# Gates of a gated graph layer: scale-and-bias passes on ScalarE and one product per pair on GpSimd

## What was changed

ScalarE makes both shares of a pair from the tanh: 1-g into a buffer of its own (`rest`) and g in place. The buffers of `rest` are taken from tiles that are not in use then: `mixed` and `expo` at place 0, two tiles of `stage_adj` later. GpSimd keeps the product. In layer 0 ScalarE makes all four pairs after the last tanh; in layer 2 three of them between the tiles. At place 1 the inverse deviation of pair 2 of the graph before moves ahead of the fourth pair's product.

```diff
@@ -257,6 +257,7 @@
         act_xt_hi = signal("act_xt_hi", turned_counts)
         act_f_hi = signal("act_f_hi", f_counts)
         act_gate = signal("act_gate", gated(T))
+        act_shares = signal("act_shares", gated(PAIRS))
         act_relu = signal("act_relu", gated(PAIRS))
         act_exp = signal("act_exp", gated(PAIRS))
         act_x = signal("act_x", every(PAIRS))
@@ -283,8 +284,6 @@
         pool_norm = signal("pool_norm", {0: PAIRS})
         pool_plain_shifted = signal("pool_plain_shifted", {CHAIN: 1})
         pool_gate = signal("pool_gate", gated(PAIRS))
-        pool_rest = signal("pool_rest", gated(PAIRS))
-        pool_kept = signal("pool_kept", gated(PAIRS))
         pool_h = signal("pool_h", {CHAIN: PAIRS})
         pool_side = signal("pool_side", {CHAIN: PAIRS, LAST: PAIRS})
         pool_var = signal("pool_var", every(PAIRS))
@@ -297,6 +296,11 @@
 
         def f_buffer(step, stage):
             return (step.place + stage) % 2
+
+        def rest(step, u):
+            if step.place == 0:
+                return (mixed, expo)[u // 2][:, u % 2]
+            return stage_adj[:, 2 + u // 2, (u % 2) * 2 * D:(u % 2 + 1) * 2 * D].rearrange("p (t d) -> p t d", d=D)
 
         def product_number(step, stage, t):
             return sum(products_in(layer) * T for layer, _ in ORDER[:step.place]) + stage * T + t
@@ -757,8 +761,18 @@
                 nc.scalar.activation(gate[:, t, :], gate[:, t, :], ACT.Tanh, scale=0.5).then_inc(act_gate.sem, 1)
 
 
+            def shares(step, u):
+                act.wait_ge(act_gate.sem, act_gate.at(step, 2 * u + 2))
+                nc.scalar.activation(rest(step, u), pair(gate, u), ACT.Copy, scale=-0.5, bias=0.5)
+                nc.scalar.activation(pair(gate, u), pair(gate, u), ACT.Copy, scale=0.5,
+                                     bias=0.5).then_inc(act_shares.sem, 1)
+
+
             def exponential(step, u):
                 act.wait_ge(dve_mix.sem, dve_mix.at(step, u + 1))
+                if step.place == 0 and u < 2:
+
+                    act.wait_ge(pool_gate.sem, pool_gate.at(step, u + 3))
                 nc.scalar.activation(expo[:, u % 2], mixed[:, u % 2], ACT.Relu, scale=-1.0).then_inc(act_relu.sem, 1)
                 act.wait_ge(act_relu.sem, act_relu.at(step, u + 1))
                 nc.scalar.activation(expo[:, u % 2], expo[:, u % 2], ACT.Exp, scale=-1.0).then_inc(act_exp.sem, 1)
@@ -826,6 +840,8 @@
                             turned(step, u)
                     if step.gated and t >= 1:
                         tanh(step, t - 1)
+                    if step.gated and step.layer and t in (2, 4, 6):
+                        shares(step, t // 2 - 1)
                     if before is not None:
                         if before.gated and t == (1 if step.gated else 5):
                             exponential(before, PAIRS - 1)
@@ -833,6 +849,8 @@
                             normalise(before, 1 + normalise_places(step).index(t))
                 if step.gated:
                     tanh(step, T - 1)
+                    for u in range(PAIRS - 1 if step.layer else 0, PAIRS):
+                        shares(step, u)
                 if step.layer == 0:
                     end_sums(step)
                 if before is not None and not step.gated:
@@ -1202,15 +1220,8 @@
                 nc.gpsimd.tensor_tensor(at, at, minus_half[:, :], ALU.pow)
 
             def gates(step, u):
-                pool.wait_ge(act_gate.sem, act_gate.at(step, 2 * u + 2))
-                pool.sem_inc(waits_apart, 1)
-                nc.gpsimd.tensor_scalar(pair(gate, u), pair(gate, u), -0.5, 0.5, ALU.mult,
-                                        ALU.add).then_inc(pool_rest.sem, 1)
-                pool.wait_ge(pool_rest.sem, pool_rest.at(step, u + 1))
-                nc.gpsimd.tensor_tensor(pair(side, u), pair(side, u), pair(gate, u), ALU.mult).then_inc(pool_kept.sem, 1)
-                pool.wait_ge(pool_kept.sem, pool_kept.at(step, u + 1))
-                nc.gpsimd.tensor_scalar(pair(gate, u), pair(gate, u), -1.0, 1.0, ALU.mult,
-                                        ALU.add).then_inc(pool_gate.sem, 1)
+                pool.wait_ge(act_shares.sem, act_shares.at(step, u + 1))
+                nc.gpsimd.tensor_tensor(pair(side, u), pair(side, u), rest(step, u), ALU.mult).then_inc(pool_gate.sem, 1)
 
 
             def inverse_deviation(step, u):
@@ -1297,8 +1308,8 @@
                 if step.layer == 0:
                     for u in range(PAIRS):
                         gates(step, u)
-                if step.place == 1:
-                    inverse_deviation(before, 2)
+                        if step.place == 1 and u == 2:
+                            inverse_deviation(before, 2)
                 if step.place == 0:
                     load_second(0)
                 if step.place == 1:
```

## The computation

```python
in_degrees = jnp.sum(jnp.abs(adj), axis=-1)
norm = ((in_degrees + 1e-06) ** (-0.5))[..., None]
f_hom = jnp.einsum('bnd,de->bne', x, theta) * norm
f_hom = jnp.einsum('bnm,bmd->bnd', adj, f_hom) * norm
f_het = jnp.einsum('bnd,de->bne', x, W_h)
gate = jax.nn.sigmoid(jnp.einsum('bnd,de->bne', x, W_t) + b_t)
out = jax.nn.elu(gate * f_hom + (1.0 - gate) * f_het)
...
x = _layernorm(x + out, axis=-1)
```

## The kernel as it stood

| | before |
|---|---|
| time, median of 3 runs | 323.08 us (322.97 to 323.37) |
| profiled execution | 325.52 us, span of the slowest core 323.7 us, of the others 319.0 to 322.4 us |
| PE (TensorE matmul) busy | 295.3 us, 91% |
| DVE (VectorE) busy | 216.8 us, 67% |
| ACT (ScalarE) busy | 151.2 us, 47% |
| POOL (GpSimd) busy | 145.4 us, 45% |
| chain that ended last | PE 54%, DVE 15%, DMA 12%, POOL 8%, issue 5%, ACT 3% |

### Its profile

How to read it: one execution, slowest core, us unless ns; L and a number is a source line. 1 busy time by engine, 2 the same in 40 slices (tenths; PEclk the granted TensorE clock), 3 DMA queues, 4 the chain that set the end, 5 groups by cost and what they waited for, 6 DMA issues and landing times.

```text
span 323.7 us, 5782 instructions; the slowest of 8 cores (319.0 to 323.7 us)
## 1 busy us (share of the span) xinstructions
PE 295.3 (91%) x2116; PEld 276.5 (85%) x2116; DVE 216.8 (67%) x473; ACT 151.2 (47%) x327; POOL 145.4 (45%) x246
## 2 busy tenths in 40 slices
PE   2699699889878999999999999999999999989990
PEld 1588599668878999999999999989998999778990
DVE  0579179967899756448874545784697649964463
ACT  2579239873185343203433311375266834543332
POOL 0146926439927810003970000549332952876633
PEclk9999989999999999999999999999999999999997
DMA  7999999952000000000000000000000000000042
GB/s 193 255 346 320 303 338 323 296 172 102 0 3 1 2 0 2 2 0 2 1 2 0 2 0 2 0 3 1 0 2 1 2 0 2 1 0 2 0 163 101
DMA packets 6846, 23.86 MB, mean 74 GB/s; under 512 B 672, under 2 KB 1056, under 8 KB 6560
## 3 DMA queue, kind: packets, MB, share of 16 engines
q1 hardware_dynamic: 4608, 15.08, 14.7%
q0 software_dynamic: 2208, 8.39, 8.7%
HBM read 21.37 MB, written 2.10 MB: 72 GB/s over the span
## 4 chain that ended last, share of the span: by engine, by line
PE 54%; DVE 15%; DMA 12%; POOL 8%; issue 5%; ACT 3%; SPq 2%; DVEq 0%; POOLq 0%; ACTq 0%
PE product_ps L557 32%; DMA stage_adj<-in_adj_rows 7%; PE x_ps L490 6%; PE product_ps L607 6%; DMA adj<-in_adj_t 5%; DVE y L1065 2%; PE product_ps L490 2%; PE product_ps L504 2%; PE logit_ps L504 2%; POOL side L1210 2%; DVE y L1061 2%; PE turn_ps L447 2%; DVE mixed L1032 1%; PE x_ps L627 1%; DVE xt_lo L953 1%
## 5 line engine op out<-in xcount | busy, mean ns | idle before, releaser
L557 PE MATMUL product_ps<-f_hi,adj 128*128 128x256 f32 x640 | 159.2, 289 | 5.2 <-DMA adj<-in_adj_t 2.4
L557 PE MATMUL product_ps<-f_lo,adj 128*128 128x256 f32 x640 | 156.1, 284 | 0.0
L557 PEld LDWEIGHTS product_ps<-f_hi,adj 128*128 128x128 f32 x640 | 123.5, 193 | 7.2 <-issue 2.8
L557 PEld LDWEIGHTS product_ps<-f_lo,adj 128*128 128x128 f32 x640 | 123.7, 193 | 0.0
L1220 POOL TENSOR_SCALAR rstd<-mean_var 128x2 f32<-128x2 f32 x32 | 9.0, 280 | 127.5 <-DVE mean_var L1084 126.6
L771 ACT ACTIVATE x<-y,shift,rstd 128x256 f32<-128x256 f32 x63 | 34.6, 597 | 50.5 <-POOL shift L1226 50.5
L681 ACT ACTIVATE xt_hi<-turn_ps 128x512 fp32r<-128x512 f32 x24 | 14.1, 596 | 51.2 <-PE turn_ps L447 51.2
L997 DVE SCALAR_TENSOR_TENSOR f_lo<-product_ps,norms,f_hi 128x256 fp32r<-128x256 f32 x40 | 19.2, 480 | 25.2 <-ACT f_hi L855 25.1
L855 ACT ACTIVATE f_hi<-product_ps,norms 128x256 fp32r<-128x256 f32 x32 | 14.5, 473 | 34.8 <-PE product_ps L557 34.8
L1011 DVE SCALAR_TENSOR_TENSOR side<-product_ps,norms,side 128x256 f32<-128x256 f32 x48 | 22.6, 474 | 9.7 <-PE product_ps L557 9.7
L490 PE MATMUL x_ps<-w_hi,xt_hi 128*128 128x512 f32 (+1 forms) x64 | 24.8, 388 | 3.8 <-DVE w_lo L1090 3.4
(11 more groups left out here) (122 smaller groups left out, 596.3 us busy)
## 6 DMA issues: line engine op xcount, KB each, us to landing
stage_adj<-in_adj_rows SPq DMA_DIRECT2D x16, 512.0 KB, 10.9
adj<-in_adj_t POOLq DMA_DIRECT2D x8, 512.0 KB, 9.1
adj<-in_adj_t POOLq DMA_DIRECT2D x2, 2048.0 KB, 15.9
x<-in_x SPq DMA_DIRECT2D x4, 512.0 KB, 7.7
stage_adj<-in_weights SPq DMA_DIRECT2D x1, 1024.0 KB, 4.9
out<-x SPq DMA_DIRECT2D x1, 1024.0 KB, 4.0
out<-x SPq DMA_DIRECT2D x3, 256.0 KB, 2.2
gate<-in_weights SPq DMA_DIRECT2D x1, 512.0 KB, 7.2
```

The lines of the kernel that those rows point to most:

```text
L557: last = nc.tensor.matmul(product_bank(step, stage, t), block, f, start=(m == 0 and part is f_hi), stop=(m == T - 1 and part is f_lo))
```

## Timing with the edit

Change in run time: -0.93%.

| | before | after |
|---|---|---|
| time, median | 323.23 us (322.97 to 323.39, 4 runs) | 320.36 us (320.19 to 320.54, 4 runs) |
| ratio | | 0.9907, 95% interval 0.9889 to 0.9924 |
| DVE / ACT / POOL busy | 216.8 / 151.2 / 145.4 us | 215.7 / 168.2 / 123.4 us |

A forecast was written before the change was run, and what follows sets the result against it. The prediction put the bound at layer 0's second graph, where TensorE idles 3.5 us: the 1.10 us wait and another 1 us of stretched passes go, VectorE is then full, 2 us come back, giving 321.1 us (319.3 to 323.0).

The forecast's parts named there:

- The step that bounds the kernel: Layer 0, second graph: TensorE idles, working 10.47 of 14 us, behind VectorE, which waits for ScalarE behind GpSimd's late shift.
- The wait of 1.10 us: Layer 0, second graph: VectorE's wait for ScalarE, held by GpSimd's late shift, goes entirely.
- The stretched passes: Layer 0, second graph: VectorE's 0.70 us pass took 1.67 us beside GpSimd; less GpSimd work wins another 1 us.
- an earlier shift: Layer 0, second graph: the first shift, put ahead of the fourth product, comes near 83 us instead of 87.4 us.
- Layer 2 and the first graph: Nothing won: the first graph waits for its adjacency anyway, and in layer 2 TensorE never idles.
- the way to a slower kernel: Layer 2, second graph: copies add 3.7 us to ScalarE; 1 us stalls in two steps give 324.1 us; slower 0.11.

## Afterwards

### Why the prediction was right, and which term of it was too small

The prediction was 321.1 us, with 319.3 to 323.0 us; measured are 320.36 us against 323.23 us, 2.9 us won where 2 us were forecast.

**The main cause.** In layer 0 of the second graph, taking two of GpSimd's three passes from each pair frees VectorE in two ways. The shift that GpSimd makes for the layer norm of the graph before reaches ScalarE 7.85 instead of 11.59 us after the last tanh (some 7 us were expected), so VectorE no longer waits 1.10 us for the tile that ScalarE normalises and TensorE turns. And VectorE's passes over two SBUF tiles are no longer stretched by GpSimd's large passes: 0.69 us each in place of 1.04, 1.09 and 1.67 us, 1.74 us in all. The two sum to 2.84 of the 2.93 us by which VectorE's way, from its first read of this step's products to its first low part of the next (the stage), became shorter, and TensorE, which waits for VectorE here, loses 0.97 us where it lost 3.46. Both costs are shown by themselves. With the copies made but the inverse deviation left behind the fourth product, VectorE waited for no turned tile, one sum pass took 1.57 us in place of 0.69 us, and the stage was 0.9 us longer than with the whole change. With the same long pass and the shift held back by small passes to 11.4 us after the tanh, VectorE waited 1.81 us, the stage was another 1.9 us longer, and the kernel took 0.9996 times the time before (0.9973 to 1.002). With one shift moved ahead but all twelve passes kept, it took 0.9972 times (0.9951 to 0.9994): the wait moved to the next turned tile, 1.24 us, and 1.07 us of the 1.74 us remained.

**The step that bounds the kernel** was put at this stage, TensorE idle for 3.5 of 14 us and VectorE short of nothing but ScalarE and time. That held: with the change made everywhere except at this step the kernel took 1.001 times the time before (0.999 to 1.003).

**The wait of 1.10 us** was to go because the shift comes early. It went.

**The stretched passes** were the term that was mis-sized. The prediction counted on 1 us with less than half of GpSimd's work left (by its rows a pair keeps 1.29 of 2.53 us, just over half); it was 1.74 us, all that there was on the path, because GpSimd's remaining large passes no longer met VectorE's long ones where VectorE was the last. The first three products still stretch one pass, to 1.68 us at 74.62 us, but VectorE then still waits 0.55 us for TensorE. The fourth product would stretch another: with the inverse deviation left behind it, the sum pass took 1.57 us in place of 0.69 us and the stage 0.9 us more. So the prediction took the moved inverse deviation for an earlier shift only, where it is worth 0.9 us by what runs beside VectorE. With 1.74 us in place of 1 us beside the 1.10 us, the sum would have been 2.8 us, and the time 320.2 us.

**Layer 2 and the first graph** were put at nothing, and the way to a slower kernel ran through ScalarE's load there. A pair's copies took some 0.63 us each and ScalarE was busy 14.87 instead of 13.45 us of 18, but TensorE stayed at 18.00 of 18 us there.

**Which passes are stretched.** The sum of two SBUF tiles took 1.57 us beside a product of GpSimd (with the copies made and the order left) and 0.69 us without, while two reads of PSUM, each with one SBUF tile, at 80.59 us of the kernel before ran in 0.88 us for both beside a product that GpSimd began at 80.01 us (0.85 us for the next two), and a statistics pass of one input took 0.43 us at 85.29 us beside GpSimd's last pass. The Trainium skill, SBUF — State Buffer, section "Who interferes with whom", says that a VectorE instruction with two SBUF inputs contends with a GpSimd instruction that reads SBUF, and one with at most one such input, outside certain modes, does not. The trace agrees with that. GpSimd is held up too: before the change, a pass that takes 0.62 us took 1.05 us at 81.96 us, begun behind VectorE's sum pass. This fits a further sentence of that section of the Trainium skill, that issue order decides who blocks.

### What to carry to other kernels

Before work is taken from an engine that is not the bottleneck, look for both of its effects: whom its last result releases, and whose instructions run longer beside it than elsewhere in the same trace. Both may stand in front of the same engine, and then half a remedy can win little: 2.9 us of this stage went with both, 0.6 us with one shift moved ahead alone, and 0.2 us with the copies and the shift held late. The same saving was worth 3 us in one of four gated steps and nothing in the others, so price it by the stage and not by the busy time, of which GpSimd lost 22 us.

### What the runs showed that was not expected

Where a GpSimd instruction stands can be worth more by what it runs beside than by when it is done: moving the fourth product behind four small passes took 0.88 us off one VectorE instruction and 0.9 us off the way from the last tanh to the next step's first low part. And moving one shift ahead by itself passed the wait on: with all passes kept, the next shift came at 90.24 us, and VectorE waited 1.24 us for the second tile in place of 1.10 us for the first.
